# Decoder layer with routed experts: rings of eight row buffers, a down projection in two parts of 88 rows, two shared tiles ahead of the routed loop and two behind, maxima 128 columns wide

**Profile.** The page is one execution under the profiler, slowest core; times in us unless marked ns, Lnnn a source line. Parts: engine busy times, 40 slices in busy tenths (PEclk is TensorE's granted clock), DMA queues, the critical chain, the costliest instruction groups (busy, mean ns, idle before and its releaser), DMA issues. The chain is left out here.

```text
span 892.6 us, 16000 instructions
## 1 busy us (share of the span) xinstructions
PE 758.8 (85%) x4687; PEld 520.4 (58%) x4687; DVE 525.9 (59%) x1210; ACT 398.3 (45%) x855; POOL 523.9 (59%) x546
## 2 busy tenths in 40 slices
PE   3888889973499999999895797479999999999995
PEld 3765556632366666666564376365656566556784
DVE  6367666631679999999964579742222222222497
ACT  0244344441268878787764642022333333333221
POOL 3346555633688888888841554164666666765332
PEclk9979999995579999999978799688999999999998
DMA  5111111100122222122112970001222322222564
GB/s 168 36 38 43 45 43 37 44 14 19 53 62 60 62 58 62 58 64 58 57 30 90 274 218 1 1 23 60 93 92 95 95 93 92 95 95 82 151 206 140
DMA packets 84364, 69.33 MB, mean 78 GB/s; under 512 B 10784, under 2 KB 78610, under 8 KB 84306
## 3 DMA queue, kind: packets, MB, share of 16 engines
q1 hardware_dynamic: 76018, 47.08, 18.5%
q0 software_dynamic: 7584, 20.72, 7.2%
q10 hardware_dynamic: 704, 0.79, 0.3%
HBM read 34.34 MB, written 14.55 MB: 55 GB/s over the span
## 5 line engine op out<-in xcount | busy, mean ns | idle before, releaser
L1563 DVE TENSOR_TENSOR routed_out<-s,routed_out 128x176 f32<-128x176 f32 x79 | 27.0, 342 | 170.3 <-ACT routed_out L1401 170.3
L1707 PE MATMUL s<-wx,routed_in 128*128 x316 | 108.9, 468 | 1.0 <-ACT routed_in L1396 1.0
L1330 POOL DMA_INDIRECT slot_rows<-routed_out,dest x79 | 78.0, 987 | 54.2 <-ACT routed_out L1407 50.6
L1300 POOL DMA_INDIRECT routed_in<-normed_rows,token x79 | 76.8, 973 | 28.2 <-issue 22.6
L844 DVE TENSOR_REDUCE b_mx<-s 128x4 f32<-128x512 f32 x128 | 84.8, 681 | 14.6 <-PE s L1000 13.2
L1000 PE MATMUL s<-b_k_spread,b_qst 96*128 96x512 f32 x128 | 64.2, 504 | 16.7 <-POOL b_k_spread L752 8.5
L436 DVE TENSOR_REDUCE mx<-s 128x4 f32<-128x512 f32 x64 | 44.0, 687 | 49.7 <-PE s L568 49.3
L752 POOL TENSOR_TENSOR b_k_spread<-kst,of_head 96x1024 fp32r<-96x1024 f32 x32 | 67.5, 2109 | 7.2 <-DMA kst<-b_qkhi 7.2
L913 ACT ACTIVATE b_pt<-s 128x1024 f32<-128x1024 f32 x64 | 65.1, 1017 | 6.8 <-PE s L1013 5.0
L1707 PEld LDWEIGHTS s<-wx,routed_in 128*128 128x128 f32 x316 | 54.9, 194 | 19.0 <-issue 2.8
L803 POOL TENSOR_TENSOR b_q_spread<-b_qst,of_head 96x1024 fp32r<-96x1024 f32 x32 | 60.5, 1889 | 6.7 <-PE s L1013 6.7
(11 more groups left out here) (283 smaller groups left out, 1965.3 us busy)
## 6 DMA issues: line engine op xcount, KB each, us to landing
qs<-qhi SPq DMA_DIRECT2D x64, 64.0 KB, 2.4
b_qst<-b_qkhi SPq DMA_DIRECT2D x64, 64.0 KB, 2.1
kst<-b_qkhi SPq DMA_DIRECT2D x64, 64.0 KB, 2.2
routed_in<-slot_rows SPq DMA_DIRECT2D x8, 512.0 KB, 4.1
routed_out<-slot_rows SPq DMA_DIRECT2D x8, 512.0 KB, 4.5
wx<-in_w_gate SPq DMA_DIRECT2D x4, 528.0 KB, 6.5
wx<-in_w_up SPq DMA_DIRECT2D x4, 528.0 KB, 7.5
x_sb<-in_x SPq DMA_DIRECT2D x4, 512.0 KB, 6.3
```

The costliest lines, as they stand in the source:

```text
L1300: nc.gpsimd.indirect_dma_start(out=xg[:, n % 4, :], out_offset=None, in_=normed_rows[:, :], in_offset=bass.IndirectOffsetOnAxis(ap=token[: ...
L1330: nc.gpsimd.indirect_dma_start(out=slot_rows[:, :], out_offset=bass.IndirectOffsetOnAxis(ap=dest[:, n:n + 1].bitcast(U32), axis=0), in_=ys ...
L1707: last = nc.tensor.matmul(s2[:, n % 2, 0, 0:2 * FE], xT[:, n % 2, P * k:P * k + P], wx[:, bass.ds(e, 1), 2 * FE * k:2 * FE * k + 2 * FE].r ...
```

**Timings so far.**

| | before |
|---|---|
| time, median of 3 (lowest to highest) | 888.54 us (888.43 to 889.66) |
| profiled execution: its own time; span | 894.54 us; 892.6 us |
| busy, TensorE / its weight loads / VectorE / ScalarE / GpSimd | 758.8 / 520.4 / 525.9 / 398.3 / 523.9 us |
| granted TensorE clock, mean | 0.918 of full |
| TensorE waits for normalised rows (line 1602, from VectorE line 1433) | 9.9 us in 2 waits, longest 5.7 |
| scatter (line 1330) / gather (line 1300) on GpSimd, 79 each | mean 987 / 973 ns |
| h product of the late units (line 1586), h_lo (line 1296) | 0.69 us VectorE, mean 1348 ns GpSimd |
| VectorE row maxima of cross-attention (line 844), 128 of them | 84.8 us busy, 14.6 us idle before |

**Reference program.**

```python
x = x + self_attention(layernorm(x))          # 16 batches x 128 rows, 16 heads of 16, one shared k and v, causal
x = x + cross_attention(layernorm(x), ctx)    # 32 heads of 8, rotary positions
h = layernorm(x).reshape(2048, 256)
probs = softmax(h @ router_w.T)               # 16 experts
top_vals, top_idx = top_k(probs, 4); top_vals /= max(top_vals.sum(-1), 1e-9)
y[e] = (silu(h @ w_gate[e]) * (h @ w_up[e])) @ w_down[e]      # 256 -> 176 -> 256
shared = (silu(h @ sh_gate) * (h @ sh_up)) @ sh_down          # 256 -> 704 -> 256
x = x + sum over the 4 chosen e of top_vals * y[e]  +  sigmoid(h @ sh_gate_w) * shared
```

**Patch.**

- The down projection of an expert is cut 88 + 88 rows and not 128 + 48, in the weights, the transposes and the matmuls.
- The buffers of gathered rows (`xg`) and of rows to scatter (`ys`) are eight and not four, and six gathers and not three go ahead. The summing reads all 16 batches into the space of the expert weights, and not in four buffers in turn.
- The table parts stand one in each unit from unit 6 on, and not two; `shared_out(0)`, which frees the accumulators of tile 0, comes after the fourth group of one-hot matrices and not after all eight. `shared_out(1)` comes ahead of the shares.
- Loads of expert weights are issued behind the stores of normalised rows.
- In the late units ScalarE copies the up result out and GpSimd multiplies, as in the early ones; VectorE did it before.
- In both attentions the maxima are padded from 32 to 128 columns, and the first value product moves next to the second.

```diff
+ET = 2
+FD = FE // 2
+RING = 8
+AHEAD_G = 6
+RANK_AT, TABLE_AT, OUT_AT = 3, 6, 3
...
-                    nc.tensor.matmul(acc[0:32, 384:512], mxs[:, (sl2 + 1) % 2].rearrange("p a h -> p (a h)"), g["nident"][:],
+                    nc.tensor.matmul(acc[:, 384:512], mxs[:, (sl2 + 1) % 2, :], g["nident"][:],
...
-                values(0)
                 if c != -2:
                     turn_x()
                 scores(3)
+                values(0)
                 values(1)
...
                 scores(0)
+                values(0, -1)
                 values(1, -1)
...
-                values(0, 0)
...
                 sp.dma_start(normed_rows[...], xn[:, n % 2]).then_inc(xn_stored[n % 2], 16)
-                if n == 0:
-                    experts(0, 6)
+            experts(0, 6)
             experts(6, 6)
...
             for b in range(NB):
-                need(sp, x_final, b - 3)
-                sp.dma_start(yb[b % 4]...).then_inc(y_in[b % 4], 16)
-                if b >= 4:
-                    sp.wait_ge(x_final, b - 3)
-                    sp.dma_start(out[b - 4], x[:, b - 4, :]).then_inc(stored, 16)
+                sp.dma_start(yb[:, b]...).then_inc(y_in[b], 16)
+            for n in range(NB - 4):
+                sp.wait_ge(x_final, n + 1)
+                sp.dma_start(out[n], x[:, n, :]).then_inc(stored, 16)
...
-                    pool.wait_ge(up_done, NCH)
-                    for n in range(3):
+                    for n in range(AHEAD_G):
+                        if n % 4 == 0:
+                            pool.wait_ge(up_done, NCH * (n // 4 + 1))
                         gather(n)
                 if u >= 1:
                     low_part(u - 1)
...
-            for u in range(EARLY, UNITS):
-                low_part(u)
+            for u in range(EARLY, UNITS + 1):
+                if u < UNITS:
+                    product(u)
+                if u > EARLY:
+                    low_part(u - 1)
...
+            for grp in range(TOPK * NB // HC):
...
+                if grp == OUT_AT:
+                    shared_out(0)
...
+            shared_out(1)
             for j in range(TOPK):
                 then(nc.vector.scalar_tensor_tensor(pick[:], ...
-            shared_out(1)
...
-                    nc.vector.tensor_copy(hT[:, n % 2, :], s2[:, n % 2, 1, 0:D]).then_inc(ht_out, 1)
+                    nc.vector.tensor_copy(hT[0:FD, n % 2, :], s2[0:FD, n % 2, 1, 0:D]).then_inc(ht_out, 1)
...
-                if TABLE_AT <= u < TABLE_AT + 4:
-                    table_part(2 * (u - TABLE_AT))
+                if TABLE_AT <= u < TABLE_AT + TOPK * NB // HC:
+                    table_part(u - TABLE_AT)
                 if u >= 2:
                     down(u - 2)
-                if TABLE_AT <= u < TABLE_AT + 4:
-                    table_part(2 * (u - TABLE_AT) + 1)
...
-                        last = nc.tensor.transpose(s2[:, n % 2, 1, P * k:P * k + P], hb[:, n % 2, P * k:P * k + P], ident[:])
+                        last = nc.tensor.transpose(s2[0:FD, n % 2, 1, P * k:P * k + P], hb[:, n % 2, FD * k:FD * k + FD], ident[:])
...
-                    nc.tensor.matmul(last2[:, n % 2, 0:D], hT[:, n % 2, 0:P], wx[:, bass.ds(e, 1), 4 * FE:4 * FE + D]..., start=True, stop=False)
-                    nc.tensor.matmul(last2[:, n % 2, 0:D], hT[0:FE - P, n % 2, P:2 * P], wx[0:FE - P, bass.ds(e, 1), 4 * FE + D:WXW]...,
-                                     start=False, stop=True).then_inc(y_done, 1)
+                    for k in range(2):
+                        col = 4 * FE + D * k
+                        last = nc.tensor.matmul(last2[:, n % 2, 0:D], hT[0:FD, n % 2, P * k:P * k + P], wx[0:FD, bass.ds(e, 1), col:col + D]...,
+                                                start=(k == 0), stop=(k == 1))
+                    last.then_inc(y_done, 1)
```

More of the change, by code:

```diff
@@ L46 @@
 UNITS = NCH * NT
-EARLY = 2 * NCH
+ET = 2
+EARLY = ET * NCH
+FD = FE // 2
 NBLK = TOPK * TOK // P + NE - 1
@@ L50 @@
 HC = 8
-RANK_AT, TABLE_AT = 3, 6
+RING = 8
+AHEAD_G = 6
+RANK_AT, TABLE_AT, OUT_AT = 3, 6, 3
 FREQ1 = 10000.0 ** -0.5
@@ L310, in self_attention @@
     mx = sb("mx", [P, UH])
-    mxs = sb("mxs", [P, 2, 2, UH])
+    mxs = sb("mxs", [P, 2, P])
     mT = sb("mT", [32, 2, P], F32R)
@@ L421, in _ @@
             last.then_inc(init, 1)
+            nc.vector.memset(mxs[:], 0.0)
             def step(j, c):
@@ L487, in step @@
                     need(dve, mT_done, b1 - 1)
-                    nc.vector.tensor_copy(paired(mxs[:, sl1 % 2, 0, :]).bitcast(F32R), mx[:].rearrange("p (g q) -> p g q", q=2)).then_inc(mx_hi, 1)
+                    nc.vector.tensor_copy(paired(mxs[:, sl1 % 2, 0:UH]).bitcast(F32R), mx[:].rearrange("p (g q) -> p g q", q=2)).then_inc(mx_hi, 1)
                     dve.wait_ge(mx_hi, b1 + 1)
-                    nc.vector.tensor_tensor(paired(mxs[:, sl1 % 2, 1, :]), mx[:].rearrange("p (g q) -> p g q", q=2), paired(mxs[:, sl1 % 2, 0, :]), ALU.subtract).then_inc(mx_split, 1)
+                    nc.vector.tensor_tensor(paired(mxs[:, sl1 % 2, UH:2 * UH]), mx[:].rearrange("p (g q) -> p g q", q=2), paired(mxs[:, sl1 % 2, 0:UH]), ALU.subtract).then_inc(mx_split, 1)
             steps(dve, step, -LN_AHEAD, 1, 2, NB)
@@ L706, in cross_attention @@
     mx = sb("b_mx", [P, UH])
-    mxs = sb("b_mxs", [P, 2, 2, UH])
+    mxs = sb("b_mxs", [P, 2, P])
     mT = sb("b_mT", [32, 2, P], F32R)
@@ L883, in step @@
                     need(dve, mT_done, b1 - 1)
-                    nc.vector.tensor_copy(mxs[:, sl1 % 2, 0, :].bitcast(F32R), mx[:]).then_inc(mx_hi, 1)
+                    nc.vector.tensor_copy(mxs[:, sl1 % 2, 0:UH].bitcast(F32R), mx[:]).then_inc(mx_hi, 1)
                     dve.wait_ge(mx_hi, b1 + 1)
-                    nc.vector.tensor_tensor(mxs[:, sl1 % 2, 1, :], mx[:], mxs[:, sl1 % 2, 0, :], ALU.subtract).then_inc(mx_split, 1)
+                    nc.vector.tensor_tensor(mxs[:, sl1 % 2, UH:2 * UH], mx[:], mxs[:, sl1 % 2, 0:UH], ALU.subtract).then_inc(mx_split, 1)
                 k_spread_half(dve, nc.vector, j, c, 1, k_spread_v)
@@ L1110, in mixture @@
     slot_rows = nc.dram_tensor("slot_rows", [TOPK * TOK + NBLK * P, D], F32, kind="Internal").ap()
-    late_hi = sb("late_hi", [P, 2, KC, TT], F32R)
-    late_lo = sb("late_lo", [P, 2, KC, TT], F32R)
+    late_hi = sb("late_hi", [P, NT - ET, KC, TT], F32R)
+    late_lo = sb("late_lo", [P, NT - ET, KC, TT], F32R)
     wx = sb("wx", [P, NE, WXW])
@@ L1175, in mixture @@
     with ExitStack() as first_half:
[L1176 to L1185, removed]
+        early_hi = first_half.enter_context(nc.sbuf_tensor("early_hi", [P, ET, KC, TT], F32R))
+        early_lo = first_half.enter_context(nc.sbuf_tensor("early_lo", [P, ET, KC, TT], F32R))
+    xhi = [early_hi[:, t] if t < ET else late_hi[:, t - ET] for t in range(NT)]
+    xlo = [early_lo[:, t] if t < ET else late_lo[:, t - ET] for t in range(NT)]
+    early = sb("routed_in", [P, ET * KC * TT])
+    later = sb("routed_out", [P, ET * KC * TT])
+    xg = early[:, 0:RING * D].rearrange("p (a n) -> p a n", a=RING)
+    xT = later[:, 0:2 * D].rearrange("p (a n) -> p a n", a=2)
+    hT = later[:, 2 * D:4 * D].rearrange("p (a n) -> p a n", a=2)
     hb = later[:, 4 * D:6 * D].rearrange("p (a n) -> p a n", a=2)
     sb_gate = later[:, 6 * D:6 * D + 2 * FE].rearrange("p (a n) -> p a n", a=2)
-    yb = [early[:, 0:4 * D], early[:, 4 * D:8 * D], later[:, 0:4 * D], later[:, 4 * D:8 * D]]
+    ys = stage[:, 0:RING * D].rearrange("p (a n) -> p a n", a=RING)
+    yb = wx[:].rearrange("p e n -> p (e n)")[:, 0:NB * TOPK * D].rearrange("p (b n) -> p b n", b=NB)
     logits_ps, ranks = last2[:, 1, :], last2[:, 0, 0:(NB + 1) * NE]
@@ L1201, in mixture @@
         "gate_done", "up_done", "silu_done", "up_out", "h_done", "h_hi", "h_lo", "down_done", "acc_out"))
[L1202 to L1206, removed]
+    x_in = [sem(f"e_x_in{i}") for i in range(RING)]
+    y_sent = [sem(f"e_y_sent{i}") for i in range(RING)]
+    (xt_done, xt_out, gu_done, silu_e, h_e, ht_done, ht_out, y_done, y_out) = (sem("e_" + n) for n in (
+        "xt_done", "xt_out", "gu_done", "silu", "h", "ht_done", "ht_out", "y_done", "y_out"))
+    y_in = [sem(f"y_in{i}") for i in range(NB)]
     y_used, x_final, stored = sem("y_used"), sem("x_final"), sem("stored")
@@ L1210, in rows_of @@
         return FS - P * (NCH - 1) if u % NCH == NCH - 1 else P
-    def summed_at(k):
-        return [b for b in range(NB) if max(2, -(-(3 * (b + 1) + 2) // 4)) == k]
     with nc.Block() as block:
@@ L1230, in experts @@
                         sp.dma_start(wx[:, first:first + n, col:col + FE], io[name][first:first + n, P * k:P * k + P, :].rearrange("e p i -> p e i")).then_inc(w_in, 16)
-                sp.dma_start(wx[:, first:first + n, 4 * FE:4 * FE + D], io["w_down"][first:first + n, 0:P, :].rearrange("e p n -> p e n")).then_inc(w_in, 16)
-                sp.dma_start(wx[0:FE - P, first:first + n, 4 * FE + D:WXW], io["w_down"][first:first + n, P:FE, :].rearrange("e p n -> p e n")).then_inc(w_in, 16)
```

(114 more changed lines are left out.)

**After the run.** The kernel now needs 2.2% less time.

| | before | after |
|---|---|---|
| time, median of 10 (lowest to highest) | 889.92 us (888.25 to 897.09) | 872.0 us (867.37 to 878.07) |
| ratio, 95% interval | | 0.9784 (0.9747 to 0.982) |
| profiled execution: its own time; span | 894.54; 892.6 us | 865.82; 864.1 us |
| TensorE / VectorE / GpSimd busy | 758.8 / 525.9 / 523.9 us | 703.3 / 544.4 / 541.8 us |

The change is worth 18 us by the medians. The forecast was 843 us, about 45 us less than before, with a range of 826 to 866 us. The spans of the two profiled executions lie 28.5 us apart, as the one before was a long one and the one after a short one.

A forecast was written before the change was run, and what follows sets the result against it. TensorE was taken to bound the routed loop. Gains of 23 (loop), 14 (ahead), 10 (attentions) and 2 us (tail) sum to 49 us; as one term may fail partly, it forecast 843 us, range 826 to 866 us.

The forecast's parts named there:

- 23 us in the routed loop: Routed loop: two down parts of 88 rows load like full ones, a block falls from 2.83 to about 2.54 us, 79 x 0.29.
- 14 us ahead of it: Ahead of the routed loop: net gain from earlier freed accumulators and unqueued stores, against a later table part and six gathers.
- 10 us in the attentions: Both attentions: switches saved by widened maxima and joined value products, up to 28 us of TensorE time, counted as 6 and 4.
- 2 us behind the loop: Tail behind the routed loop: VectorE, freed of products, gives 2 us.
- 0.10 and 0.20 us per block: Routed loop: down parts take 0.53 and 0.63 us against 0.43; the excess is the price of entering and leaving smaller row counts.
- The 12.1 us wait for freed accumulators: Ahead of the loop: tile 0's accumulators, freed after the fourth table group and not all eight, cost TensorE some 1.5 us.
- the 4 us of the forecast: Ahead of the loop: stores of normalised rows no longer queue behind expert weights, about 4 us gained.
- six gathers of 7.5 us: Ahead of the loop: six gathers (7.5 us) stand before the last low part, named as counting against the gain.
- 6 us in self-attention and 4 us in cross-attention: Attentions: gains counted from saved switches; self-attention's VectorE waits for scores, cross-attention's VectorE is nearly full.
- VectorE's 49 us of waiting for scores: Self-attention: VectorE waits 49 us for the scores, cited beside the 6 us counted from saved TensorE switches.
- delayed value products: Attentions, part of the strongest way to a slower kernel: the delayed values cancel the attentions' gain; slower at chance 0.05.
- The forecast's own way to a slower kernel: Row count not the cost, attention and gather gains lost, GpSimd's products stretch 12 late units by 0.5 us: 894.5 us; chance 0.05.

**Why the prediction was wrong.**

The forecast summed four gains: 23 us in the routed loop, 14 us ahead of it, 10 us in the attentions, 2 us behind the loop. The first two held in size; the attentions and the part behind the loop turned into losses.

**The loop held, and it is the main cause of the gain.** The forecast read the extra time of the two parts of the down projection, 0.10 and 0.20 us per block, as the price of going into and out of a matmul of 48 rows. With the split in 88 and 88 rows alone the kernel took 872.41 us and the loop 206.9 in place of 228.8 us, while the whole change takes 872.0 us with a loop of 202.8 us. With parts of 112 and 64 rows the loop stayed at 228.9 us, with 104 and 72 rows it was 206.6 us. Elsewhere in the kernel matmuls of 64 rows that follow each other start every 0.12 us, as those of 128 rows do, and only the switch takes longer. So the price belongs to the switch to a matmul of 64 rows or fewer and back. It was a little more than forecast: a block fell from 2.83 to 2.49 us, by 0.34 and not 0.29 us, as the transposes behind it also take 0.22 and not 0.27 us. The Trainium skill's page "TensorEngine Tiling (Array Packing)", section "Key Properties", says that changing the tiling mode drains TensorE. The traces fit this if 64 rows or fewer count as another mode; they show the 0.34 us and not the drain itself.

**Ahead of the loop the size held, in part by luck.** From the end of cross-attention to the loop it took 119.9 to 123.7 us in the four kernels with the old order and 109.3 to 109.6 us in the four with the new one, 10 to 14 us. The 12.1 us wait for freed accumulators fell to 0.3 us, and TensorE's waits for normalised rows fell from 9.9 to 5.7 us, the 4 us of the forecast. But these two gains alone make up its 14 us (12.1 - 1.5 + 4 = 14.6): it named six gathers of 7.5 us against them, and its sum has no term for them. GpSimd made the last low part of h only behind them, and TensorE waited 12.3 us for it, where the longest such wait was 3.3 us before. In the two profiles TensorE's idle time in this stretch fell by only 5.4 us (35.6 to 30.2 us). The other 5.1 us came from its busy time (84.2 to 79.1 us), at a mean granted clock of 0.84 in place of 0.80 of full, which the forecast did not count on.

**The attentions are the step that failed most.** The forecast said that saved switches would give 6 us in self-attention and 4 us in cross-attention. Putting both attentions back made the changed kernel faster, 860.43 in place of 872.0 us, and putting back one line, the place of self-attention's first value product, gave the same 860.58 us. The forecast treated VectorE's 49 us of waiting for scores as a sign that TensorE's work sets the pace. It does not: the chain output projection, add to x on VectorE, transposes, projections sets it, as the transposes write the accumulators that the add reads. The value product had run for free inside TensorE's wait for that add. Moved behind the wait, it joined the chain of every batch: the waits for the add grew from 13.9 to 23.7 us over 11 batches, and self-attention ended at 209.5 and 215.1 us in two profiled executions with the new order, against 197.0 to 205.0 us in six with the old one. A term of -6 us was one of about +10 us. The forecast did name delayed value products among the ways to a slower kernel, but only as cancelling the gain. The granted clock from 60 to 140 us was also lower in the new order (0.91 and 0.88 of full, against 0.95 to 0.98), which no run separates from the longer waits. In cross-attention the saved switches gave 2 to 3 us (275.8 to 276.6 against 278.1 to 280.4 us): TensorE's busy time there fell from some 37 to some 34 of 40 us, but VectorE stays busy for 37 of 40 us and the pace hardly moved.

**Behind the loop the forecast missed a cost.** It said that VectorE, freed of the late products of the shared expert, would end 2 us sooner. The stretch got longer, 60.8 to 66.5 us, and 64.7 to 66.8 us in the three kernels with these products on GpSimd. VectorE's weighted sums of the routed rows are slowed while a tensor operation of GpSimd runs: these groups of the kernel after (count, busy us, mean ns) are of 852 to 858 us, where GpSimd was busy for 3.94 us and the DMA queues stood still, and of 858 to 864 us, where GpSimd was idle:

```profile
L1584 DVE SCALAR_TENSOR_TENSOR x_sb<-wx,share,x_sb 128x256 f32<-128x256 f32 x7 | 6.4, 932 | 0.2
...
L1584 DVE SCALAR_TENSOR_TENSOR x_sb<-wx,share,x_sb 128x256 f32<-128x256 f32 x4 | 1.9, 484 | 0.1
```

The change put 12 products of 1.36 us on GpSimd beside its 12 subtractions, and the mean sum went from 564 to 825 ns. With these products back on VectorE and the rest of the change kept, it was 570 ns, and the stretch 61.5 us. As VectorE frees the accumulators of the third tile only after eight batches of sums, TensorE also waited 5.4 us there, until 837 us; since VectorE itself ends the kernel, the sums are what counts. The forecast's own way to a slower kernel held 6 us for GpSimd's products stretching the late units; the size is near, but what they stretched was VectorE's sums. The Trainium skill's "GPSIMD Engine Reference", section "1. Specifications", lists the SBUF interfaces as shared with VectorE, with contention for VectorE instructions that are in a 2-port mode or have two SBUF inputs. The sums read x and the routed rows from there, and the trace agrees, with 932 against 484 ns.

By these stretches the change comes to about -26 (loop), -13 (ahead), -2.5 (cross-attention), +10 (self-attention) and +5.5 (behind), together -26 us; the medians show 18 us. The difference is of the size of self-attention's scatter between executions. That scatter goes in part with the granted clock: with the same self-attention as before, it ended at 204.7 and 205.0 us where the clock was 0.89 of full in the first 60 us, and at 197.0 to 199.8 us where it was 0.94. Why the clock differs there stays open. Against the forecast the attentions are off by some 21 us (a gain of 10 us forecast, a loss of 11.6 us by the medians of 872.0 and 860.43 us) and the part behind the loop by some 8 us; the two are about as much as the 29 us by which the forecast missed.

**What to carry to other kernels.**

Look at the row counts of neighbouring matmuls: a part of 64 rows or fewer between full ones cost 0.34 us each time here, and cutting 176 rows as 88 and 88 took it away without a column less of work. Saved engine time is worth something only where that engine sets the pace; here a value product that ran inside a wait was free, and moved behind the wait it cost some 10 us over 16 batches. Before work goes to an idle GpSimd, look at what VectorE does at the same time: with 12 more products there 64 sums took 15.6 us more.

**What was not expected of the hardware.**

- The price of the switch starts between 72 and 64 rows: the down projection's part of 72 rows takes 0.43 us for 256 columns, the part of 64 rows 0.62 us with the way out.
- GpSimd seems to hold VectorE's operations for whole instructions and not to slow all of them by a share. In the kernel after, the median of the 64 sums behind the loop is 485 ns, as before, while the longest took 2768 ns. A one-hot operation of 0.39 us took 2.74 us where two GpSimd operations of 1.29 and 1.26 us, one behind the other, ran beside it:

```profile
573.12 2.74 DVE L1540 TENSOR_SCALAR stage<-stage,lane 128x632 bf16<-128x632 bf16 x1
573.16 1.29 POOL L1309 TENSOR_TENSOR h_full<-h_full,silu_gate 64x512 f32<-64x512 f32 x1 [2.17 <-ACT h_full L1379]
...
574.42 1.26 POOL L1297 TENSOR_TENSOR h_lo<-h_full,h_hi 128x512 fp32r<-128x512 f32 x1
...
578.40 0.39 DVE L1540 TENSOR_SCALAR stage<-stage,lane 128x632 bf16<-128x632 bf16 x1
```

- The same hold is in self-attention of the kernels before and after: VectorE's two operations on the keys, of 0.34 us each at the median, took 2.53 us together beside two masking operations of GpSimd of 1.09 and 1.08 us. It stands ahead of the add that TensorE waits for, and no run took it away.
